# A chain of cross-attention layers: order of the second masked bias, and place of the last grouped score product

## The diff under test

In the setup, GpSimd builds the second bias right behind the first, and makes the four low parts of wq afterwards. In the bodies, the eighth score product of ph 1 moves from ahead of the last output products of ph 0 to just ahead of the first score product of ph 2; the steps that follow from it on ScalarE (`copied`), VectorE (`evac`) and GpSimd (`less_max`) move behind the making of x's high and low parts for the masked layer (`xb_hi`, `xb_lo`). The count `evac` is split: the masked phases' subtractions count on the new semaphore `shifted`, and the waits follow.

```diff
# TensorE, grouped_grouped
                 scores(it, 1, STEPS - 2, first)
-                scores(it, 1, STEPS - 1, first)
                 transposes(it, 2, 0, first)
                 out_part(it, 1, 3, 0)
                 out_part(it, 1, 2, 1)
...
# TensorE, masked_grouped
                 transposes(it, 2, 1, first)
+                scores(it, 1, STEPS - 1, first)
                 scores(it, 2, 0, first)
...
# ScalarE, exp
-                k = 4 * it + ph
-                act.wait_ge(S["evac"], 8 * k + u + 1)
+                if ph < 2:
+                    act.wait_ge(S["evac"], 8 * (2 * it + ph) + u + 1)
+                else:
+                    act.wait_ge(S["shifted"], 8 * (2 * it + ph - 2) + u + 1)
...
# ScalarE, body, ph 1
-                    copied(it, 1, u)
-                    if u == STEPS - 1:
+                    if u < STEPS - 1:
+                        copied(it, 1, u)
+                    else:
                         pt_hi(it, 2, 0)
                     exp(it, 1, u - 1)
...
                 xb_hi(it, 1)
+                copied(it, 1, STEPS - 1)
                 pt_hi(it, 2, 1)
...
# VectorE, body, ph 1
-                for u in range(1, STEPS):
+                for u in range(1, STEPS - 1):
...
                     evac(it, 1, u, first)
-                    if u < STEPS - 1:
-                        sums(it, 1, u - 1, first)
+                    sums(it, 1, u - 1, first)
...
                 xnew(it, 1)
                 xb_lo(it, 1)
+                evac(it, 1, STEPS - 1, first)
                 sums(it, 1, STEPS - 2, first)
...
# GpSimd, setup
             for lp in range(PAIRS):
                 if lp:
                     pool.wait_ge(S["bias_b"], lp)
-                    for c in range(DC):
-                        ws_lo(0, c)
...
                 pool.dma_start(sAux[lp], aux[:, :]).then_inc(S["aux_st"], 16)
 
+            for c in range(DC):
+                ws_lo(0, c)
             pool.wait_ge(S["idented"], 4)
...
# GpSimd, body, ph 1
-                for u in range(STEPS):
+                for u in range(STEPS - 1):
                     less_max(it, 1, u)
-                    if 0 < u < STEPS - 1:
+                    if u > 0:
                         norm(it, 1, u - 1)
...
                 xb_lo(it, 1)
+                less_max(it, 1, STEPS - 1)
                 norm(it, 1, STEPS - 2)
```

More of the change, by code:

```diff
@@ L116, in bass_cross_attention_stack @@
                  "c_made c_f c_eq c_m1 c_m2 c_m3 c_both c_sel c_scale bias_a bias_b aux_st zero idented ld_vg "
-                 "ld_kg ld_x0 ld_x1 ld_aux stored0 stored1 scores copied biased maxed evac "
+                 "ld_kg ld_x0 ld_x1 ld_aux stored0 stored1 scores copied biased maxed evac shifted "
                  "exped hsummed summed normed trans prodd pt_hi pt_lo mixed ot_hi ot_lo outd xnew xb_hi xb_lo_p xb_lo_d "
@@ L1044, in evac @@
                     dve.wait_ge(S["copied"], 16 * it + 8 * ph + u + 1)
-                    if not (first and ph == 0 and u < 2):
-                        dve.wait_ge(S["evac"], 8 * k + u - 1)
+                    if ph == 0 and u < 2 and not first:
+                        dve.wait_ge(S["shifted"], 16 * it + u - 1)
+                    elif ph == 1 or u >= 2:
+                        dve.wait_ge(S["evac"], 8 * (2 * it + ph) + u - 1)
                     dve.reduce_max(hmax[u % 2], own, AX_X).then_inc(S["maxed"], 1)
@@ L1055, in evac @@
                 dve.wait_ge(S["biased"], 16 * it + 8 * (ph - 2) + u + 1)
-                dve.wait_ge(S["evac"], 8 * k + u - 1)
+                if ph == 2 and u < 2:
+                    dve.wait_ge(S["evac"], 16 * it + 16 + u - 1)
+                else:
+                    dve.wait_ge(S["shifted"], 8 * (2 * it + ph - 2) + u - 1)
                 dve.reduce_max(hmax[u % 2], own, AX_X).then_inc(S["maxed"], 1)
@@ L1059, in evac @@
                 dve.tensor_tensor(own, own, hmax[u % 2].unsqueeze(2).broadcast_to([P, HH, KEYS]), ALU.subtract
-                                  ).then_inc(S["evac"], 1)
+                                  ).then_inc(S["shifted"], 1)
             def sums(it, ph, u, first):
```

## The computation

```python
# grouped (layers 0, 2)
q = rmsnorm(x, norm_w) @ wq;  k = cond @ wk;  v = cond @ wv
x = x + (softmax(q k^T / sqrt(32)) v) @ wo
# masked (layers 1, 3)
q = x @ Wq;  k = ctx @ Wk;  v = ctx @ Wv
col_bias[:, token_indices_A] = -20 * (1 - mask_A)
col_bias[:, token_indices_B] = -20 * (1 - mask_B)
x = x + (softmax(q k^T * 0.125 + col_bias) v) @ Wo + bo
```

## Where the time went without the edit

| | |
|---|---|
| time, median of 3 runs | 1560.08 us (1559.84 to 1560.52) |
| profiled execution, own time | 1558.53 us |
| its span | 1556.7 us |
| PE busy | 1522.4 us (98%) |
| PEld busy | 1233.7 us (79%) |
| DVE busy | 1004.1 us (64%) |
| POOL busy | 881.2 us (57%) |
| ACT busy | 750.1 us (48%) |
| chain that ended last | PE 90%, POOL 4%, DVE 2% |

### One profiled run, no edit

One profiled execution on the slowest core, in us unless ns is written; L12 is line 12 of the kernel. 1 busy time (PEld: TensorE's weight loads), 2 busy tenths in 40 slices (PEclk: granted clock), 3 DMA queues, 4 the chain that ended last, 5 costly groups with the idle time before them and its releaser, 6 DMA issues.

```text
span 1556.7 us, 22870 instructions
## 1 busy us (share of the span) xinstructions
PE 1522.4 (98%) x8224; PEld 1233.7 (79%) x8224; DVE 1004.1 (64%) x1661; ACT 750.1 (48%) x1317; POOL 881.2 (57%) x809
## 2 busy tenths in 40 slices
PE   7995999999999999999999999999999999999998
PEld 7985887788778877788778877887778877887787
DVE  5774658766676657765776657665776577665664
ACT  4564566335733465336633574346533563256331
POOL 0054467556764676467745675467745775568431
PEclk9997999999999999999999999999999999999999
DMA  9998572122321331132212232143113231222201
GB/s 338 340 402 297 205 256 88 35 79 89 109 61 34 133 116 48 35 117 72 100 41 71 95 109 61 31 135 116 42 41 94 87 99 51 65 95 88 55 1 54
DMA packets 109071, 170.62 MB, mean 110 GB/s; under 512 B 25504, under 2 KB 58784, under 8 KB 102944
## 3 DMA queue, kind: packets, MB, share of 16 engines
q1 hardware_dynamic: 104976, 151.59, 29.7%
q10 hardware_dynamic: 3824, 17.04, 2.7%
q0 software_dynamic: 160, 0.53, 0.1%
HBM read 117.48 MB, written 51.65 MB: 109 GB/s over the span
## 4 chain that ended last, share of the span: by engine, by line
PE 90%; POOL 4%; DVE 2%; DMA 1%; ACT 1%; issue 1%; SPq 1%; ACTq 0%; DVEq 0%; POOLq 0%
PE OB L379 16%; PE OB L381 15%; PE OB L380 15%; PE SB L379 10%; PE SB L381 9%; PE SB L380 9%; PE TB L508 5%; PE MX L546 4%; POOL xhl L1299 2%; PE MX L508 2%; POOL prob L1264 1%; PE SB L487 1%; DMA s_fm<-prob 1%; PE OB L434 1%; PE OB L431 1%
## 5 line engine op out<-in xcount | busy, mean ns | idle before, releaser
L1270 POOL TENSOR_TENSOR prob<-prob,small 128x512 f32<-128x512 f32 x256 | 278.7, 1091 | 288.9 <-DVE small L1072 288.9
L1264 POOL TENSOR_TENSOR prob<-prob,small 128x512 f32<-128x512 f32 x128 | 136.3, 1065 | 142.0 <-DVE small L1047 142.0
L1053 DVE SCALAR_TENSOR_TENSOR prob<-SB,aux 128x512 f32<-128x512 f32 x128 | 88.0, 688 | 199.0 <-PE SB L381 199.0
L379 PE MATMUL SB<-foldM,xhl 128*128 128x512 f32 x512 | 203.0, 396 | 4.4 <-POOL xhl L1299 2.5
L379 PE MATMUL OB<-pT,foldN 128*128 128x512 f32 x512 | 204.9, 400 | 0.0
L381 PE MATMUL SB<-foldM,xhl 128*128 128x512 f32 x512 | 199.8, 390 | 0.0
L380 PE MATMUL OB<-pT,foldN 128*128 128x512 f32 x512 | 199.8, 390 | 0.0
L381 PE MATMUL OB<-pT,foldN 128*128 128x512 f32 x512 | 199.8, 390 | 0.0
L380 PE MATMUL SB<-foldM,xhl 128*128 128x512 f32 x512 | 199.4, 389 | 0.0
L795 ACT ACTIVATE prob<-prob 128x512 f32<-128x512 f32 x128 | 80.5, 629 | 172.8 <-DVE prob L1059 172.0
L1047 DVE TENSOR_REDUCE small<-prob 128x8 f32<-128x512 f32 x128 | 87.4, 683 | 109.8 <-ACT prob L804 109.8
(11 more groups left out here) (136 smaller groups left out, 3833.7 us busy)
## 6 DMA issues: line engine op xcount, KB each, us to landing
prob<-in_wkvM_dram SPq DMA_DIRECT2D x32, 512.0 KB, 8.4
ring<-s_fm SPq DMA_DIRECT2D x64, 256.0 KB, 5.4
ring<-s_fn SPq DMA_DIRECT2D x128, 128.0 KB, 2.6
out_dram<-x ACTq DMA_DIRECT2D x15, 1024.0 KB, 3.9
s_fm<-prob SPq DMA_DIRECT2D x16, 512.0 KB, 7.7
wraw<-in_wqG_dram SPq DMA_DIRECT2D x8, 1024.0 KB, 8.4
s_fn<-x SPq DMA_DIRECT2D x16, 512.0 KB, 5.5
ring<-in_xT_dram SPq DMA_DIRECT2D x32, 256.0 KB, 3.2
```

Of the source, the lines that this page charges most:

```text
L379: pe.matmul(out, a_hi, b_hi, start=start, stop=False)
L1053: dve.scalar_tensor_tensor(out=own, in0=bank, scalar=M_SCALE, in1=row, op0=ALU.mult, op1=ALU.add).then_inc(S["biased"], 1)
L1264: pool.tensor_tensor(own, own, hmax[u % 2].unsqueeze(2).broadcast_to([P, HH, KEYS]), ALU.subtract).then_inc(S["evac"], 1)
L1270: pool.tensor_tensor(own, own, rsum[u % 2].unsqueeze(2).broadcast_to([P, HH, KEYS]), ALU.mult).then_inc(S["normed"], 1)
```

## Timing with the edit

Change in run time: -1.2%.

The changed kernel took 1541.35 us (median of 4 runs, 1540.13 to 1542.08), against 1560.05 us for the kernel before: a ratio of 0.9879, 95% interval 0.9862 to 0.9896. That is 18.7 us less. Run again beside the last two experiments, it took 1541.87 us against 1560.10 us (ratio 0.9888, 0.9871 to 0.9904).

A forecast was written before the change was run, and what follows sets the result against it. TensorE, busy for 98% of the span, was taken to bound the kernel. From 1560 us, 13 us in the setup and 3 us at the seams came off, giving 1544 us, range 1539 to 1551 us.

The forecast's parts named there:

- this wait: Setup: ScalarE idles 11.99 us up to 138.54 for the second bias; with the clock up to 14.5 us, taken as 13.
- the 2.5 us: Setup, 140 to 150 us: 5.13 busy us of TensorE at half speed cost about 2.5 us more.
- keep its clock: Setup: with the idle time filled, TensorE keeps its clock, saving about 2.5 us.
- only 8.4 us: Setup: gain left if all transfer work of the two next windows, idle 3.9 and 4.5 us, had to come first.
- 1.5 us off: Setup: up to 14.5 us taken as 13 us, since most loads were expected to be ahead already.
- The seams: Each body: moved product fills the wait for x's low part, 0.71 us in the first; about 0.4 us at eight seams, 3 us.
- a new wait of 0.3 us: Output product: TensorE reaches it 0.7 us before 245.54, operand ready at 245.09; about 0.4 us won per seam.
- the step that it reckoned with: Each body: the moved score product, about 0.7 us of matmuls, fills TensorE's wait for the low part of x.
- The prediction's way to a slower kernel: Late last step of ph 1 delays ph 2's transposes some 2 us in eight bodies, setup gives 8: 1568 us; slower 0.03.

The follow-up runs named there:

- the last two experiments: Kernel after with score product put back and low part of x last in masked phases' first score products: 1535.78 us; same with two x loads moved later: 1534.72 us.

## Looking back

### Why the prediction was right

**The main cause.** ScalarE stood 11.99 us in the setup, in front of work for TensorE, until GpSimd had built the second masked bias. VectorE, which works on what ScalarE makes, idled 14.28 us up to 141.02 us, and TensorE 14.80 us behind it. With the bias built earlier ScalarE's wait is gone: this part of the change alone took the time from 1559.78 to 1545.25 us, 14.5 us of the 18.7 us (12.5 to 16.7 us by the interval). TensorE's waits for VectorE's copies of x (total us, times, longest us), in the kernel before and with this part alone:

```profile
PE OB L431 <- DVE x L993: 15.0, 2, 14.8
```

```profile
PE OB L431 <- DVE x L993: 2.4, 2, 1.8
```

The prediction named this wait and gave 13 us for it: 12 us of wait and 2.5 us of clock, less 1.5 us for the transfers. The forecast of 1544 us (1539 to 1551) held the measured 1541.35 us.

**The wait, and not GpSimd's order as such.** With the bias left late and only ScalarE's wait moved behind its setup loop, 9.6 us were won. The rest was lost to a new wait of 5.3 us for x ahead of the first q product. So both are in play: nothing that TensorE needs may stand behind the wait, and what stands behind it must not itself be late.

**The clock.** The prediction added 2.5 us for TensorE's work at a granted clock of 0.50, the lower level of 1.2 GHz, after 10 us in which it had worked 0.07 us. With 60 extra matmuls put into this idle stretch and ScalarE's wait left in place, the clock stayed at 1.00 from 130 to 150 us and 1.3 us were won (ratio 0.9987, 0.9978 to 0.9996, so 0.6 to 3.4 us). The lower clock thus costs something, and the 2.5 us are neither confirmed nor refuted: they lie within the interval, and the filled kernel's clock fell later, to 0.52 and 0.63 from 156 to 160 us, where it had been 1.00. How much ScalarE's backlog set the pace there no run shows by itself. Nor does TensorE keep its clock in the changed kernel, as the prediction said: it is 0.83 from 140 to 150 us. The Trainium skill (TensorE: Matmul & The Clock Gate, Part 1: The HAM clock gate) says that "the default state is throttled, and activity releases the throttle"; the trace agrees, with 0.69 and 0.50 in and behind the idle stretch and 1.00 there when it is filled. The Trainium skill's rule that the penalty is the throttled time by one minus the clock ratio (TensorE: Matmul & The Clock Gate, Terms) would give an estimate of 8 us, from the 16 us at the lower level that the two stretches of 10 us from 130 us on amount to ((1 - 0.69) / 0.5 x 10 + 10); the measured 1.3 us decides, and TensorE worked only 5.20 us of these 20.

**The transfers.** The prediction feared that they would leave only 8.4 us if all of their work in the idle stretch had to come first, and took 1.5 us off. The 14.5 us suggest that most of that work could wait. With half of the weight loads left out from step 12 on, the change gave 19.8 us instead of 18.7 us, so the transfers kept back about 1 us, which is within the spread of the runs. In the kernel after they run at 408 to 410 GB/s from 120 to 150 us; the Trainium skill (DMA: Bandwidth & Descriptors, Where 436 GB/s comes from) puts the ceiling of the ports at 435 GB/s, and the trace stays just below it.

**The seams: the size was too small, and the gain comes from another step than the one named.** The prediction said that the moved score product would fill TensorE's wait for the low part of x, less a new wait of 0.3 us, and gave 0.4 us at each of eight seams, 3 us in all. The part in the bodies alone gave 4.7 us (ratio 0.997, 0.9958 to 0.9981), and mark to mark the eight seams became 5.1 us shorter. But with the product put back to its old place, and only the order on ScalarE, VectorE and GpSimd kept as changed, the time was 1541.41 us, the same as with the full change. The wait shrinks because the low part of x no longer stands behind the last step of ph 1. In the first seam before, GpSimd made that step's subtraction from 248.52 to 249.56 us and turned to x at 249.59; VectorE took its maximum from 247.58 and turned to the new x at 248.17 us. Rows of the first seam, before and after:

```profile
247.58 0.68 DVE L1047 TENSOR_REDUCE small<-prob 128x8 f32<-128x512 f32 x1
248.17 2.47 DVE L1083 TENSOR_TENSOR x<-OB,x 128x512 f32<-128x512 f32 x4
248.52 1.04 POOL L1264 TENSOR_TENSOR prob<-prob,small 128x512 f32<-128x512 f32 x1
249.59 2.98 POOL L1299 TENSOR_TENSOR xhl<-x,xhl 128x512 fp32r<-128x512 f32 x2
```

```profile
236.39 2.68 DVE L1092 TENSOR_TENSOR x<-OB,x 128x512 f32<-128x512 f32 x4
237.81 2.54 POOL L1308 TENSOR_TENSOR xhl<-x,xhl 128x512 fp32r<-128x512 f32 x2 [0.44 <-ACT xhl L831]
```

Counted from the last mixing product of ph 1 (242.64 us before, 231.45 us after), VectorE turns to x after 4.94 us instead of 5.53 us, and GpSimd has both of its low parts made after 8.90 us instead of 9.93 us: 1.03 us earlier, and that seam is 1.01 us shorter. The new wait of the output product that the prediction feared is real, and small: the changed kernel's weight loads show it eight times, 2.5 us in all. The waits of the weight loads for the low part of x (total us, times, longest us), in the kernel before, with the product put back, and in the changed kernel:

```profile
PEld SB L379 <- POOL xhl L1299: 9.8, 16, 1.1
```

```profile
PEld SB L379 <- POOL xhl L1308: 7.6, 16, 0.7
```

```profile
PEld SB L379 <- POOL xhl L1308: 4.3, 9, 0.7
PEld OB L379 <- DVE foldN L960: 2.5, 8, 0.3
```

The lines for the low part count two places of each body: the seam, and the start of ph 3, where about 0.46 us stays in all three kernels. At the seam of the second body the wait is 0.70 us before, 0.47 us with the product put back, and gone in the changed kernel:

```profile
422.18 0.19 PEld L379 LDWEIGHTS SB<-foldM,xhl 128*128 128x128 f32 x1 [0.70 <-POOL xhl L1299]
```

```profile
408.92 0.19 PEld L379 LDWEIGHTS SB<-foldM,xhl 128*128 128x128 f32 x1 [0.47 <-POOL xhl L1308]
```

So the moved product does fill what is left of the wait, as the prediction said, but the new wait of 0.3 us takes most of it back, and no time is won by it: that seam takes 10.72 us with the product moved and 10.70 us without. The reordering of the other engines does the work. The move with the other engines left in their old order was not run, nor was each engine's order by itself. What the prediction summed up at the seams came out near the truth by luck: the step that it reckoned with gives nothing, and the one that gives was not in its sum.

**The other side.** The prediction's way to a slower kernel was that the last step of ph 1, made later, would hold up the transposes of ph 2. Nothing of it shows: from the first to the last mixing product of ph 2 both kernels take 29.4 us in each body.

**Further.** Letting TensorE take the low part of x last in the first score product of each masked phase, with the product in its old place, brought the time to 1535.78 us, against 1541.87 us for the changed kernel on the same chip. That is the same wait, taken from the other end.

### What to carry to other kernels

When an engine runs a fixed program, a wait delays all that stands behind it: look in the timeline for long idle time on the engine that feeds the bottleneck, and move the producer, or the wait, to where that time already passes. At a seam between two phases, put the operations that the bottleneck waits for ahead of those that have slack, before moving the bottleneck's own work; test the two apart, since either can look like the cause. Where an operand comes in two parts, use first the part that is ready first.

### What the runs showed of the hardware

The time that the waits of TensorE's matmuls give for a seam is less than what it costs: in the kernel before they showed 2.5 us in eight waits for the low part of x, while mark to mark the seams became 5.1 us shorter. A matmul after a wait is drawn longer (0.50 us against 0.39 us), and part of the time shows only as waits of the weight loads. And 60 extra matmuls in an idle stretch made a kernel faster by 1.3 us (ratio 0.9987, 0.9978 to 0.9996): the granted clock was 1.00 in and behind that stretch, where it had been 0.69 and 0.50, though it fell to 0.52 and 0.63 from 156 to 160 us.
